# Other PSUM banks for two attentions, and one buffer and one queue for the last stage's loads

## The edit

The S1 scores get three slots of two banks in place of two, the value accumulators move to banks 0 and 1, and the warm matmul goes ahead of the scores, into the bank that they write next. In F1 the transposes of Q and K, the transposes of the weights of both heads, and the outputs of both heads move to other banks, and the score tile of g1 begins at column 2816 in place of 3072. In FL the two double-buffered inputs become single ones, and both loads go on SyncE's queue. The F1 part called `f1_back` is unchanged.

```diff
--- before.py
+++ after.py
@@ -293,8 +293,8 @@
     assert F2END < LIMIT, f"F2 region overflow {F2END}"
 
     cur[0] = R0
-    XF1 = [nxt(f"XF1_{i}", (128, 4096), F32) for i in (0, 1)]
-    XF2 = [nxt(f"XF2_{i}", (128, 4096), F32) for i in (0, 1)]
+    XF1 = nxt("XF1", (128, 4096), F32)
+    XF2 = nxt("XF2", (128, 4096), F32)
     OUTT = [nxt(f"OUTT{i}", (128, 512), F32) for i in (0, 1)]
     FLEND = cur[0]
     assert FLEND < LIMIT
@@ -508,8 +508,12 @@
         rVV = f"VVT{cp % 2}"
 
         def emit_S(kc, qb):
-            c0 = 2048 + (kc % 2) * 1024
+            c0 = 1024 * (1 + kc % 3)
             rS = psb(c0, c0 + 1024)
+            op("tensor",
+               lambda h, o2=PS[:, c0:c0 + 512]: h.matmul(
+                   o2, WQ[:, 0:128], WQ[:, 0:512], start=True, stop=True),
+               r=["WQ"], w=psb(c0, c0 + 512), tag="S1 warm")
             for g in range(2):
                 gb = 64 * g
                 lhs = kv[gb:gb + 64, kc * 128:kc * 128 + 128]
@@ -521,10 +525,6 @@
                             tile_position=(gb, 0)),
                    r=[rK, rQ], w=psb(c0 + g * 512, c0 + g * 512 + 512),
                    tag="S1 S")
-            op("tensor",
-               lambda h: h.matmul(PS[:, 0:512], WQ[:, 0:128], WQ[:, 0:512],
-                                  start=True, stop=True),
-               r=["WQ"], w=psb(0, 512), tag="S1 warm")
             op("scalar",
                lambda h, d=P2[kc % 2], s=PS[:, c0:c0 + 1024]: h.activation(
                    d[:], s, AF.Exp, scale=1.0 / 1024.0),
@@ -534,7 +534,7 @@
             p2 = P2[kc % 2]
             rP = f"P2{kc % 2}"
             for g in range(2):
-                ab = 512 + 1024 * g
+                ab = 512 * g
                 for qs in range(4):
                     lhs = p2[:, g * 512 + qs * 128:g * 512 + qs * 128 + 128]
                     rhs = vvt[:, g * 2080 + kc * 65:g * 2080 + kc * 65 + 65]
@@ -770,8 +770,7 @@
             pieces.append(ht_piece)
 
             def qkv_piece(tt, nh):
-                qc = (nh if nh < 2 else 3) * 512
-                pq = PS[:, qc:qc + 512]
+                pq = PS[:, nh * 512:nh * 512 + 512]
                 for mc in range(8):
                     lhs = HT[:, mc * 512 + tt * 128:mc * 512 + tt * 128 + 128]
                     rhs = WQKV[:, mc * 1536 + nh * 512:mc * 1536 + nh * 512 + 512]
@@ -779,7 +778,7 @@
                        lambda h, o_=pq, l_=lhs, r_=rhs, st=(mc == 0),
                               sp=(mc == 7):
                        h.matmul(o_, l_, r_, start=st, stop=sp),
-                       r=["HT", "WQKV"], w=psb(qc, qc + 512),
+                       r=["HT", "WQKV"], w=psb(nh * 512, nh * 512 + 512),
                        tag="F1 qkv")
                 if nh == 0:
                     op("scalar", lambda h, tt=tt: h.copy(
@@ -792,9 +791,9 @@
                 else:
                     vd = VRING[slot][:, tt * 520:tt * 520 + 520].rearrange(
                         "p (hh r) -> p hh r", r=65)[:, :, 0:64]
-                    vs = PS[:, 1536:2048].rearrange("p (hh d) -> p hh d", d=64)
+                    vs = PS[:, 1024:1536].rearrange("p (hh d) -> p hh d", d=64)
                     op("scalar", lambda h, d=vd, s2=vs: h.copy(d, s2),
-                       r=psb(1536, 2048), w=[rV], tag="F1 vev")
+                       r=psb(1024, 1536), w=[rV], tag="F1 vev")
             for tt in range(4):
                 for nh in range(3):
                     pieces.append(lambda tt=tt, nh=nh: qkv_piece(tt, nh))
@@ -895,18 +894,16 @@
             def tr_piece(which, hp):
                 (hb, rhb, dstT, rdst) = ((QHB, "QHB", qt2, rQ2),
                                          (KHB, "KHB", kt2, rK2))[which]
-                tb0, tf0, tf1 = ((3072, 1536, 2048) if which == 0
-                                 else (2048, 1024, 1536))
                 for tt in range(4):
-                    pt = PSH[:, tb0 + tt * 128:tb0 + tt * 128 + 128]
+                    pt = PSH[:, 3072 + tt * 128:3072 + tt * 128 + 128]
                     op("tensor", lambda h, o_=pt, s2=hb, tt=tt, hp=hp:
                        h.transpose(o_, s2[:, tt * 512 + hp * 128:
                                         tt * 512 + hp * 128 + 128], IDBF[:]),
-                       r=[rhb, "IDBF"], w=psb(tf0, tf1), tag="F1 tr")
-                src = PSH[:, tb0:tb0 + 512]
+                       r=[rhb, "IDBF"], w=psb(1536, 2048), tag="F1 tr")
+                src = PSH[:, 3072:3584]
                 op("vector", lambda h, d=dstT, hp=hp, s2=src: h.tensor_copy(
                     d[:, hp * 512:hp * 512 + 512], s2),
-                   r=psb(tf0, tf1), w=[rdst], tag="F1 trev")
+                   r=psb(1536, 2048), w=[rdst], tag="F1 trev")
             for which in range(2):
                 for hp in range(4):
                     pieces.append(lambda which=which, hp=hp:
@@ -924,7 +921,7 @@
                 kb_lo = max(0, 4 * w_ + qt - 4)
                 kb_hi = 4 * w_ + qt
                 nb = kb_hi - kb_lo + 1
-                sc0 = 2048 + 1024 * g
+                sc0 = 2048 + 768 * g
                 spsum = PS[:, sc0:sc0 + 1024]
                 rS = psb(sc0, sc0 + nb * 128)
                 lhs = qt2[gb:gb + 64, hp * 512 + qt * 128:
@@ -977,19 +974,17 @@
                 rPB = f"PB{g + 2 * (qt % 2)}"
                 ptb = PTB[g]
                 rPT = f"PTB{g}"
-                sb0, sf0, sf1 = ((3072, 1536, 2048) if g == 0
-                                 else (2048, 1024, 1536))
                 for jj in range(nb):
-                    pt = PSH[:, sb0 + jj * 128:sb0 + jj * 128 + 128]
+                    pt = PSH[:, 3072 + jj * 128:3072 + jj * 128 + 128]
                     op("tensor", lambda h, o2=pt, d=pbuf, jj=jj:
                        h.transpose(o2, d[:, jj * 128:jj * 128 + 128],
                                    IDBF[:]),
-                       r=[rPB, "IDBF"], w=psb(sf0, sf1), tag="F1 ptr")
-                src = PSH[:, sb0:sb0 + nb * 128]
+                       r=[rPB, "IDBF"], w=psb(1536, 2048), tag="F1 ptr")
+                src = PSH[:, 3072:3072 + nb * 128]
                 op("vector", lambda h, d=ptb, s2=src, nb=nb: h.tensor_copy(
                     d[:, 0:nb * 128], s2),
-                   r=psb(sf0, sf1), w=[rPT], tag="F1 ptev")
-                oc0 = 1920 if g == 0 else 1408
+                   r=psb(1536, 2048), w=[rPT], tag="F1 ptev")
+                oc0 = 3584 + 128 * g
                 ops_ = PS[:, oc0:oc0 + 65]
                 for jj, kb in enumerate(range(kb_lo, kb_hi + 1)):
                     ksl = (kb // 4) % 3
@@ -1281,30 +1276,26 @@
             :, :, 512 * c:512 * c + 512]
         s2 = xS["xE"].rearrange("(m p) t -> p m t", p=128)[
             :, :, 512 * c:512 * c + 512]
-        xf1, rF1 = XF1[c % 2], f"XF1_{c % 2}"
-        xf2, rF2 = XF2[c % 2], f"XF2_{c % 2}"
-        dma("sync", xf1[:].rearrange("p (m t) -> p m t", t=512), s1,
-            w=[rF1], tag="FL load1")
-        dma("gpsimd", xf2[:].rearrange("p (m t) -> p m t", t=512), s2,
-            w=[rF2], tag="FL load2")
-        op("vector", lambda h, xf1=xf1, xf2=xf2: h.tensor_tensor(
-            xf1[:], xf1[:], xf2[:], ALU.add),
-           r=[rF1, rF2], w=[rF1], tag="FL add")
-
-        def fl_apply(mc, rmub, rrsb, c=c, xf1=xf1, rF1=rF1):
+        dma("sync", XF1[:].rearrange("p (m t) -> p m t", t=512), s1,
+            w=["XF1"], tag="FL load1")
+        dma("sync", XF2[:].rearrange("p (m t) -> p m t", t=512), s2,
+            w=["XF2"], tag="FL load2")
+        op("vector", lambda h: h.tensor_tensor(XF1[:], XF1[:], XF2[:], ALU.add),
+           r=["XF1", "XF2"], w=["XF1"], tag="FL add")
+
+        def fl_apply(mc, rmub, rrsb, c=c):
             ot = OUTT[mc % 2]
             rO = f"OUTT{mc % 2}"
-            op("vector", lambda h, mc=mc, ot=ot, xf1=xf1: h.tensor_tensor(
-                ot[:], xf1[:, mc * 512:mc * 512 + 512], MUB[:], ALU.subtract),
-               r=[rF1, rmub], w=[rO], tag="FL ap1")
+            op("vector", lambda h, mc=mc, ot=ot: h.tensor_tensor(
+                ot[:], XF1[:, mc * 512:mc * 512 + 512], MUB[:], ALU.subtract),
+               r=["XF1", rmub], w=[rO], tag="FL ap1")
             op("vector", lambda h, ot=ot: h.tensor_tensor(
                 ot[:], ot[:], RSB[:], ALU.mult),
                r=[rO, rrsb], w=[rO], tag="FL ap2")
             dma("scalar", out_h[mc * 128:mc * 128 + 128, 512 * c:512 * c + 512],
                 ot[:], r=[rO], w=[f"hbm_out_{mc}_{c}"], tag="FL out")
 
-        ln_channel(512,
-                   lambda mc, xf1=xf1: xf1[:, mc * 512:mc * 512 + 512], [rF1],
+        ln_channel(512, lambda mc: XF1[:, mc * 512:mc * 512 + 512], ["XF1"],
                    RBT, R2T, MUB, RSB, fl_apply, tagp=f"flln{c}")
 
     stats = P.emit()
```

## What the kernel has to compute

```python
# layer 0, seq_postln; x is (8, 4096, 1024)
x = _layernorm(x + attn(x))     # full attention, 16 heads of 64, scale 1/32
x = _layernorm(x + ffn(x))      # two layers of the following

def _layer(x, ...):             # DIM 1024, 8 heads of 64, WINDOW 512, HID 2730
    qkv = shift_token(x) @ wqkv
    q, k, v = split into 8 heads
    q = l2norm(q) * qs;  k = l2norm(k) * ksc
    q, k = rotary_xpos(q, k)
    o = local_attention(q, k, v)    # each token sees itself and 512 before it
    x = x + o @ wo
    h = layernorm(shift_token(x)) * lg + lb
    a, g = split(h @ w1 + b1, 2)
    x = x + (a * gelu(g)) @ w2 + b2
    return x
```

## Where the time went without the edit

| | |
|---|---|
| time, median of 2 runs | 10,639.13 us (10,611.07 to 10,667.18) |
| the profiled execution's own time | 10,686.72 us, span 10,685.2 us |
| spans of the 8 cores | 10,518.4 to 10,685.2 us |
| TensorE busy | 6,972.9 us (65%) |
| VectorE, ScalarE, GpSimd busy | 3,138.1, 3,205.3, 928.6 us |
| S1, 0 to 4300 us: TensorE, ScalarE busy, granted clock | 3,029.1, 2,139.3 us, 0.83 |
| F1 of layer 0, 4300 to 5900 us: TensorE, VectorE busy, clock | 813.4, 554.6 us, 0.61 |
| F2 of layer 0, 5900 to 7450 us: TensorE, VectorE busy, clock | 1,140.3, 495.2 us, 0.76 |
| FL, 10400 to 10690 us: TensorE, VectorE busy, mean DMA | 95.7, 193.4 us, 142 GB/s |

### Profiler output for the unedited kernel

How to read it: one execution, slowest core, us unless ns; L and a number is a source line. 1 busy time by engine, 2 the same in 40 slices (tenths; PEclk the granted TensorE clock), 3 DMA queues, 4 the chain that set the end, 5 groups by cost and what they waited for, 6 DMA issues and landing times.

```text
span 10685.2 us, 154944 instructions; the slowest of 8 cores (10518.4 to 10685.2 us)
## 1 busy us (share of the span) xinstructions
PE 6972.9 (65%) x54762; PEld 4139.6 (39%) x55296; DVE 3138.1 (29%) x7206; ACT 3205.3 (30%) x4193; POOL 928.6 (9%) x1830
## 2 busy tenths in 40 slices
PE   5877878778777534545518888854455435888873
PEld 3433434334344212222306666632222223666650
DVE  1112021120211233343413333324434422333336
ACT  3564745647465311221201111112222211111110
POOL 0000000000000021121100000012212200000000
PEclk9988988889897765655557777876556556777775
DMA  2000000000000101001040000020010031000013
GB/s 50 17 9 25 1 25 17 9 25 1 25 9 9 40 25 48 24 24 39 25 85 19 24 24 25 25 58 24 26 47 24 24 84 25 25 25 25 25 61 144
DMA packets 191709, 337.52 MB, mean 32 GB/s; under 512 B 15504, under 2 KB 81040, under 8 KB 187876
## 3 DMA queue, kind: packets, MB, share of 16 engines
q1 hardware_dynamic: 97096, 159.69, 5.0%
q0 software_dynamic: 20128, 67.17, 3.2%
q10 hardware_dynamic: 73728, 100.70, 2.6%
HBM read 277.24 MB, written 100.66 MB: 35 GB/s over the span
## 4 chain that ended last, share of the span: by engine, by line
PE 43%; DVE 18%; ACT 14%; issue 9%; DMA 9%; POOL 4%; another core or an unknown queue 1%; DVEq 1%; ACTq 0%; POOLq 0%; SPq 0%
ACT P L529 12%; PE PS L1211 6%; PE PS L1216 6%; PE PS L1248 6%; PE PS L781 4%; PE PS L544 3%; DVE NMX L950 3%; PE PS L520 2%; PE PS L441 2%; DVE PTB L989 2%; DMA xD<-X2T 2%; PE PS L1000 2%; DMA W2S<-w 2%; PE PS L525 2%; DMA xB<-X2T 1%
## 5 line engine op out<-in xcount | busy, mean ns | idle before, releaser
L529 ACT ACTIVATE P<-PS 128x1024 bf16<-128x1024 f32 x2048 | 2020.7, 1022 | 714.8 <-PE PS L520 396.8
L1211 PE MATMUL PS<-H2B,W1S 128*128 128x256 bf16 x5632 | 1408.6, 295 | 46.8 <-DVE H2B L1189 26.8
L1216 PE MATMUL PS<-H2B,W1S 128*128 128x256 bf16 x5632 | 1407.7, 295 | 0.0
L544 PE MATMUL PS<-VVT,P 128*128 128x65 bf16 x16384 | 892.7, 199 | 436.9 <-ACT P L529 344.4
L544 PEld LDWEIGHTS PS<-VVT,P 128*128 128x128 bf16 x16384 | 703.5, 101 | 771.1 <-issue 704.3
L1248 PE MATMUL PS<-ACTB,W2S 128*128 128x256 bf16 (+1 forms) x5632 | 832.7, 313 | 190.7 <-DVE X3T L1253 187.8
L1000 PE MATMUL PS<-VRING,PTB 128*128 128x65 bf16 x2400 | 203.5, 229 | 1062.9 <-DVE PTB L989 1062.9
L520 PE MATMUL PS<-QV,KV 64*128 64x512 bf16 x4096 | 857.6, 413 | 13.2 <-issue 9.8
L959 ACT ACTIVATE PB<-PS,NMX,INB 128x640 bf16<-128x640 f32 (+4 forms) x512 | 434.0, 850 | 1349.5 <-DVE NMX L954 827.2
L1248 PEld LDWEIGHTS PS<-ACTB,W2S 128*128 128x128 bf16 (+1 forms) x5632 | 601.1, 110 | 435.9 <-issue 283.6
L525 PE MATMUL PS<-WQ 128*128 128x512 bf16 x1632 | 675.3, 414 | 0.0
(11 more groups left out here) (163 smaller groups left out, 7625.9 us busy)
## 6 DMA issues: line engine op xcount, KB each, us to landing
W1S<-w POOLq DMA_DIRECT2D x2, 10920.0 KB, 72.4
XCs<-xT SPq DMA_DIRECT2D x8, 2048.0 KB
XRs<-xT SPq DMA_DIRECT2D x64, 256.0 KB
xA<-X1Ts ACTq DMA_DIRECT2D x64, 256.0 KB, 2.0
XR<-xA SPq DMA_DIRECT2D x64, 256.0 KB
xB<-X2T ACTq DMA_DIRECT2D x64, 256.0 KB, 3.2
xC<-X3T ACTq DMA_DIRECT2D x128, 128.0 KB, 1.7
XR<-xC SPq DMA_DIRECT2D x64, 256.0 KB
```

Of the source, the lines that this page charges most:

```text
L529: lambda h, d=P2[kc % 2], s=PS[:, c0:c0 + 1024]: h.activation(d[:], s, AF.Exp, scale=1.0 / 1024.0),
L544: h.matmul(PS[:, ab + qs * 65:ab + qs * 65 + 65], l_, r_, start=st, stop=sp),
L1211: h.matmul(pa[0:M, :], l_, r_, start=st, stop=sp),
L1216: h.matmul(pg[0:M, :], l_, r_, start=st, stop=sp),
```

## Forecast, written ahead of the run

Three places bound differently: TensorE's in-order work in local attention, ScalarE running back to back in the first attention, exposed loads in the last stage. 10,639 + 430 + 60 + 120, about 11,250 us; predicted 11,230, range 11,000 to 11,400.

## Timing with the edit

The kernel now needs 8.0% more time.

The changed kernel takes 11,470.93 us (median of 11 runs, 11,366.13 to 11,568.45), against 10,616.04 us (median of 10 runs) before. The ratio is 1.080, 95% interval 1.074 to 1.087: slower by 8%. Medians are of all runs, while ratios leave out those in which one die had a lower granted clock, so that a ratio can differ from the quotient of its medians.

A forecast was written before the change was run, and what follows sets the result against it.

The forecast's parts named there:

- The wait for the first head's exp: Local attention: g1's scores wait for g0's exp, 2.43 us later in 224 blocks; 544 us gross, 430 us net.
- The shared tail banks: Local attention: sharing these banks should cost next to nothing, since TensorE's order already separates them.
- A third score slot buys nothing: First attention: no gain, as the scores stand behind weights-times-values work that had already waited for the exp.
- The warm matmul ahead of the scores: First attention: 0.2 to 0.3 us more before the scores opens ScalarE gaps, 0.03 us on 2,048 rounds: 60 us.
- handovers: First attention: added without a size to 0.33 us of values and 0.39 us of scores between exp and scores' end.
- The last stage: Residual and norm: both loads exposed one after the other, 8 us each; 16 us for 7 chunks, 8 first: 120 us.
- the case in which only the last stage pays: Whole kernel, strongest way to end not slower: GpSimd and loading x bound the windows, added waits fall idle; about 10,780 us.

## Looking back

### Why the prediction had the waits right and the sum too low

The main cause of the 8% is one offset in the local attention. With the second head's scores moved from column 3072 to 2816, and nothing else changed, the two local attentions grew from 1,687 and 1,682 us to 1,944 and 1,942 us: 517 of the 873 us that the whole change added. The helper tracks PSUM by whole banks, both heads' 640-column tiles now touch the sixth bank, and TensorE, which works in order, stood idle for 2.44 us in a block until the first head's exp had read it.

The forecast of 11,230 us (11,000 to 11,400) said slower, and named this wait; the measured 11,471 us lies outside the range. Two steps failed: the warm matmul was given 60 us and cost 200 us, and the local attentions were given 430 us and cost 545 us, because nothing was put down for TensorE's own work, which took 95 us longer at a lower granted clock. By the terms of the sum:

- **The wait for the first head's exp.** Predicted at 2.43 us a block, 544 us gross for 224 blocks, less about a fifth that would vanish behind GpSimd's rotation: 430 us. The trace has 2.44 us in the median of 226 such waits. TensorE's idle time in the two stages grew by 450 us with the whole change, and by 423 us with the offset alone, so the net was near the forecast, but partly by luck. VectorE's wait for the rotated keys fell only from 173.8 to 152.3 us; 49 us vanished at the casts of the next window's input, for which TensorE waits once in a window (215.1 to 165.9 us). What the forecast left out is the clock. TensorE was busy for 1,756 us with as many matmuls (10,560) as took it 1,661 us before, at a granted clock of 0.56 in place of 0.58 and 0.59, and the median matmul of the projection took 631 ns in place of 407. With the offset alone it was busy for 88 us more. That the longer idle time brought the clock down fits both kernels, but no run tests it by itself.
- **The shared tail banks "should cost next to nothing".** Half right. With the scores kept apart, the rest of the change left the two stages 49 and 51 us over before. Together with the scores' wait, it made only 28 us more than that wait alone.
- **A third score slot buys nothing.** Right: with the warm matmul behind the scores again and three slots kept, the first attention took 3,681 us against 3,684 before.
- **The warm matmul ahead of the scores.** Right in kind and mis-sized: predicted 0.03 us a round and 60 us, measured 200 us; moved alone, it made 196 us. The chain that matters runs from an exp's end over the values and the scores to the start of the exp after next, while one exp runs. The forecast had 0.33 us of values and 0.39 us of scores in it and left the "handovers" between the engines without a size. The trace of the changed kernel gives them: 0.13 us from an exp's end to the values, and 0.18 us from the scores' end, as the profile models it, to the exp. So before the change the chain took about 0.13 + 0.33 + 0.39 + 0.18 = 1.03 us against an exp of 1.01 to 1.04 us: there was no slack, and the 0.22 us that the moved matmul adds went straight into a gap of 0.20 us in every second round. At a granted clock of 1.00 the mean round grew from 1.04 to 1.14 us, or by 0.106 us before rounding, which over some 1,730 such rounds is 183 of the 200 us. At 0.50 a round takes 1.52 us in both kernels.
- **The last stage.** Right: predicted 120 us, measured 125. The loads took 9.5 and 8.8 us, not 8, and landed one after the other in front of each add. A chunk takes 55 to 57 us, depending on the core, where it took 37.6 to 39.0 us: some 17 us more, where the term had 16.

The sum by measured terms is 545 + 200 + 125 = 870 us, where the forecast had 430 + 60 + 120 = 610 us. Of the 260 us between them 140 are the warm matmul, 115 the local attentions (95 of them TensorE's longer work) and 5 the last stage. Two sums of the forecast are loose: its terms give 11,249 us, 19 more than its 11,230, and the case in which only the last stage pays gives 10,759 us, not 10,780.

The wait itself can't simply be dropped, although the two tiles' columns (2048 to 2687 and 2816 to 3455) don't overlap. The Trainium skill, page "PSUM — Partial Sum Buffer", section "PSUM bank collisions raise a hardware error", says that PSUM has to be guarded by bank (and quadrant of partitions), not by address, because two engines at once on one bank and quadrant collide even at disjoint columns. No run here shows it: the same layout with a finer tracking wasn't tried. What the runs show is the price of obeying the rule with this layout, 2.44 us a block.

### What to carry to other kernels

Before moving a PSUM tile, write down which banks it touches at its full width, and who reads them. Where banks are tracked whole, a tile that spills 128 columns into one holds it as much as a tile that fills it, and an in-order TensorE then stands still for the whole reduce, exp and handover of the other reader. A filler instruction belongs where the engine waits anyway (here between the scores and the next values, ahead of the wait for the exp), not between a result and the one who waits for it. A third buffer didn't help here, because the instruction that fills it already stood behind one that had waited for the first. Discount a wait in a chain only by idle time for which a row names another engine, look at the granted clock of a stage to which idle time is added, and size the handovers before calling something slack.

### What was not expected of the hardware

The slack of ScalarE's cycle was smaller than one reads from busy times. At the full clock 0.33 us of values, 0.39 us of scores and the 0.22 us that the moved matmul adds make 0.94 us, less than the 1.04 us of a round, and yet the mean round grew to 1.14 us. The two handovers between the engines, 0.13 and 0.18 us, bring the chain to 1.25 us, and the 0.21 us over are the gap in every second round (0.20 us in the rows). The same edit costs nothing at the lower clock, 1.52 us a round either way at 0.50, so its price depends on how often TensorE is granted 2.4 GHz.

In the local attentions the clock is itself a part of the loss: the added waits came with a lower granted clock (0.58 and 0.59 before, 0.56 after), and the same matmuls kept TensorE busy for 95 us more.
